# Writing out the loops of a gated delta-rule layer, and 64-column stationary operands in one merge of its triangular inverse

## The edit

All hardware loops, on all engines, are written out as Python loops, so that the head number, the semaphore counts and the addresses are constants. In steps 6 and 7 of the merge the stationary operand is cut from 128 to 64 columns, those whose results are used; the output then has 64 partitions in place of 128, and the copies that follow are the same.

```diff
             load_v(1)
             blocks_back(0)
-            with sp.Fori(0, (NK - 2) // 2) as pair:
-                for parity in range(2):
-                    body(pair * 2 + parity, True, True)
+            for n in range(NK - 2):
+                body(n, True, True)
...
                     elif step == 6:
-                        mm = pe.matmul(out_[:, i * 64:(i + 1) * 64], nmat[0:64, m], T1[0:64, m, 0:64],
+                        mm = pe.matmul(out_[64:P, i * 64:(i + 1) * 64], nmat[0:64, m, 64:P], T1[0:64, m, 0:64],
                                        start=True, stop=True)
                     else:
-                        mm = pe.matmul(out_[:, i * 64:(i + 1) * 64], Xm[64:P, m], U1[64:P, m, 64:P],
+                        mm = pe.matmul(out_[0:64, i * 64:(i + 1) * 64], Xm[64:P, m, 0:64], U1[64:P, m, 64:P],
                                        start=True, stop=True)
...
-            with pe.Fori(0, (NK - 2) // 2) as pair:
-                for parity in range(2):
-                    body(pair * 2 + parity, parity, True, True)
+            for n in range(NK - 2):
+                body(n, n % 2, True, True)
...
             gate_up(0, 0)
-            with pe.Fori(0, (FT - 2) // 4) as four:
-                for i in range(1, 5):
-                    gate_up(four * 4 + i, i % 4)
-                    down(four * 4 + (i - 1), i - 1)
+            for e in range(1, FT - 1):
+                gate_up(e, e % 4)
+                down(e - 1, (e - 1) % 4)
...
-            with a.Fori(0, FT) as e:
+            for e in range(FT):
                 for b in range(B):
...
             hidden(0, 0)
-            with d.Fori(0, (FT - 2) // 2) as pair:
-                hidden(pair * 2 + 1, 1)
-                weigh(pair * 2)
-                hidden(pair * 2 + 2, 0)
-                weigh(pair * 2 + 1)
+            for e in range(1, FT - 1):
+                hidden(e, e % 2)
+                weigh(e - 1)
```

More of the change, by code:

```diff
@@ L564, in _ @@
             mask_rows(1)
-            with po.Fori(0, (NK - 2) // 2) as pair:
-                for parity in range(2):
-                    body(pair * 2 + parity, True, True)
+            for n in range(NK - 2):
+                body(n, True, True)
             body(NK - 2, True, False)
@@ L1076, in _ @@
             decays(1, 1)
-            with a.Fori(0, (NK - 2) // 2) as pair:
-                for parity in range(2):
-                    body(pair * 2 + parity, parity, True, True)
+            for n in range(NK - 2):
+                body(n, n % 2, True, True)
             body(NK - 2, 0, True, False)
@@ L1388, in _ @@
             silu(1, 3)
-            with d.Fori(0, (NK - 2) // 2) as pair:
-                for parity in range(2):
-                    body(pair * 2 + parity, parity, True, True)
+            for n in range(NK - 2):
+                body(n, n % 2, True, True)
             body(NK - 2, 0, True, False)
```

## The program it belongs to

```
M = -tril((k_beta @ k.T) * decay, k=-1)
T = solve_triangular(eye - M, eye, lower=True)
v_new, k_cumdecay = T @ v_beta, T @ (k_beta * exp(g))
for each chunk:                       # lax.scan, state 128x128 per head
    attn = tril((q @ k.T) * decay)
    vn = v_new - k_cumdecay @ state
    out = (q * exp(g)) @ state + attn @ vn
    state = state * exp(g_last) + (k * exp(g_last - g)).T @ vn
y = x + layernorm(rms_gated(out, silu(z)) @ W_out)
out = y + layernorm(experts(layernorm(y)))   # 8 routed experts, top 2, and a shared one
```

## Baseline

| | before |
|---|---|
| time, median of 3 runs | 1746.54 us (1740.94 to 1747.7) |
| profiled execution, span | 1737.9 us |
| instructions in the span | 27724 |
| PE busy | 1513.2 us (87%), 8440 matmuls |
| PE weight loads (PEld) busy | 1207.9 us (70%) |
| DVE busy | 1237.9 us (71%) |
| ACT busy | 763.6 us (44%) |
| POOL busy | 615.1 us (35%) |
| mean granted TensorE clock | 0.928 of full speed |
| the chain that ended last | PE 66%, DVE 17%, issue 8%, POOL 6%, ACT 2% |

### Its profile

The page is one execution under the profiler, slowest core; times in us unless marked ns, Lnnn a source line. Parts: engine busy times, 40 slices in busy tenths (PEclk is TensorE's granted clock), DMA queues, the critical chain, the costliest instruction groups (busy, mean ns, idle before and its releaser), DMA issues.

```text
span 1737.9 us, 27724 instructions
## 1 busy us (share of the span) xinstructions
PE 1513.2 (87%) x8440; PEld 1207.9 (70%) x8440; DVE 1237.9 (71%) x2550; ACT 763.6 (44%) x1758; POOL 615.1 (35%) x557
## 2 busy tenths in 40 slices
PE   3659998989989998999899999999899999893996
PEld 2338686768777776868586867777686868783553
DVE  3676968686877868686868685786769696545556
ACT  1433645445454545454545455363536454441110
POOL 2234434261625242534434251524244444303000
PEclk8779999999999999999999999998999999997898
DMA  1021111011111111111102010111111110102010
GB/s 47 29 67 34 35 25 38 9 45 23 43 27 37 31 37 33 38 31 38 33 10 52 11 45 22 37 31 37 33 37 31 37 25 8 25 1 61 19 36 24
DMA packets 173321, 55.70 MB, mean 32 GB/s; under 512 B 108288, under 2 KB 173056, under 8 KB 173152
## 3 DMA queue, kind: packets, MB, share of 16 engines
q1 hardware_dynamic: 173152, 53.62, 12.9%
HBM read 46.11 MB, written 7.47 MB: 31 GB/s over the span
## 4 chain that ended last, share of the span: by engine, by line
PE 66%; DVE 17%; issue 8%; POOL 6%; ACT 2%; POOLq 0%; DMA 0%; DVEq 0%; ACTq 0%
PE bank L656 8%; PE bank L667 6%; PE bank L700 5%; PE bank L774 4%; PE bank L849 4%; PE bank L730 4%; PE bank L637 4%; DVE y L1166 3%; PE bank L632 3%; PE bank L714 3%; PE bank L630 3%; PE bank L628 3%; PE bank L626 3%; DVE prod L1232 3%; PE bank L741 3%
## 5 line engine op out<-in xcount | busy, mean ns | idle before, releaser
L1166 DVE SCALAR_TENSOR_TENSOR y<-bank,taps_v,y 128x511 f32<-128x511 f32 (+2 forms) x192 | 142.3, 747 | 78.2 <-ACT y L902 73.6
L1166 DVE SCALAR_TENSOR_TENSOR y<-bank,taps_qk,y 128x511 f32<-128x511 f32 (+2 forms) x192 | 140.6, 746 | 12.7 <-ACT y L902 8.2
L501 POOL TENSOR_TENSOR n<-nmat,merge 128x512 f32<-128x512 f32 x64 | 85.8, 1376 | 179.3 <-DVE nmat L1215 179.3
L511 POOL TENSOR_TENSOR Xm<-Xm,gz 128x512 f32<-128x512 f32 x64 | 86.0, 1354 | 164.8 <-DVE Xm L1289 157.2
L656 PE MATMUL bank<-xnT,Wv 128*128 128x512 f32 x256 | 128.5, 639 | 16.6 <-issue 15.8
L774 PE MATMUL bank<-Wo,T 128*128 128x256 f32 x512 | 136.6, 427 | 5.1 <-ACT T L1003 4.6
L1215 DVE TENSOR_TENSOR nmat<-bank,dec 128x256 f32<-128x256 f32 x128 | 48.4, 419 | 129.4 <-PE bank L700 126.5
L476 POOL TENSOR_TENSOR rr<-ss,l_consts 128x16 f32<-128x16 f32 x16 | 3.5, 221 | 370.0 <-DVE ss L1188 370.0
L667 PE MATMUL bank<-Wz,xnT 128*128 128x256 f32 x512 | 133.1, 407 | 0.0
L1232 DVE TENSOR_TENSOR prod<-ublk,nblk 128x4 f32<-128x4 f32 (+6 forms) x224 | 126.1, 563 | 6.2
L656 PE MATMUL bank<-xnT,Wqk 128*128 128x512 f32 x256 | 121.0, 599 | 9.5 <-DMA Wqk<-L_attn_W_qkvz_dram 7.9
(11 more groups left out here) (181 smaller groups left out, 3494.3 us busy)
## 6 DMA issues: line engine op xcount, KB each, us to landing
dec<-decay_rows SPq DMA_DIRECT2D x32, 512.0 KB, 5.0
Wqk<-L_attn_W_qkvz_dram SPq DMA_DIRECT2D x16, 256.0 KB, 2.8
Wv<-L_attn_W_qkvz_dram SPq DMA_DIRECT2D x16, 256.0 KB, 5.4
UT<-inv_blocks SPq DMA_DIRECT2D x256, 16.0 KB, 1.9
Wz<-L_attn_W_qkvz_dram SPq DMA_DIRECT2D x16, 256.0 KB, 3.5
Wo<-L_attn_W_out_dram SPq DMA_DIRECT2D x16, 256.0 KB, 4.2
attn<-_attn_hidden_states_dram SPq DMA_DIRECT2D x2, 1024.0 KB, 5.7
raw_blocks<-nmat SPq DMA_DIRECT2D x128, 16.0 KB, 1.7
```

The lines of the kernel that those rows point to most:

```text
L501: po.tensor_tensor(dst[:, ms], nmat[:, ms], mask[:].unsqueeze(1).to_broadcast([P, 4, P]), ALU.mult).then_inc(s["n_ready"], 1)
L511: po.tensor_tensor(core[:, ms], core[:, ms], gz[:, ms], ALU.mult).then_inc(s["x_gated"], 1)
L1166: t = d.scalar_tensor_tensor(y[:, j, back:], ring_a[j % 4][:, 0:S - back], tap_of(TAPS - 1 - back, j), y[:, j, back:], ALU.mult, ALU.add)
```

## Measured

Faster: a run takes 4.3% less time than it did.

The changed kernel took 1668.65 us (median of 4 runs, 1667.01 to 1672.26) where the kernel before took 1743.74 us (median of 4, 1737.74 to 1747.7): 75 us less, a ratio of 0.957 (95% interval 0.954 to 0.961). The profiled execution took 1669.8 us, its span is 1668.1 us, 69.8 us less than the span before.

The account below looks back on a forecast made before the run. TensorE was taken as the bound, 87% busy with 66% of the chain that ended last. From 1746.5 us it took off 36 (steps 6 and 7), 14 (wait for issue) and 2 (experts' loops): 1694 us, range 1666 to 1720.

Parts of the forecast that it names:

- a fifth off both for the recurrence: Taken off the 45 us of merge steps 6 and 7 for the recurrence's turns between VectorE and TensorE, leaving 36 us.
- the loops at 16 us: Gain from writing out loops: 14 us from the first projection's wait for issue, 2 us from the experts' small loops.
- The two steps are limited by the columns of their stationary operand: Merge steps 6 and 7: loading 128 stationary columns sets their 3.78 us; with 64 about half, 1.9 us each.
- Step 6 stands ahead of the Gram matrices and shifts everything: VectorE waits for the Gram matrices in every head, so step 6's cut of 1.9 us a head should shift everything behind.
- Step 7 gives half of its cut: Step 7 gives nothing in one head, beside VectorE's work, and most of its cut in the next: 0.9 us a head.
- The wait for issue at the end of a round goes, 14 us: A loop round's first projection waited 15.8 us for issue over the run; without branches nearly all goes, 14 us.
- The experts' loops give 2 us: TensorE is busy most of the time in the experts' small loops, so writing them out gives only 2 us.
- The longer program costs nothing in fetching: Written-out loops fetch the same instructions, reused or straight, so no other cost was expected.

## Afterwards

### Why the prediction was right, and which of its terms were not

The prediction was 1694 us (1666 to 1720), 52 us less than the 1746.5 us that it started from; the changed kernel took 1668.65 us, 75 us less (ratio 0.957, 0.954 to 0.961). The main cause is the shorter step 6 of the merge, the second the loop on TensorE. With the loops written out alone the kernel took 1708.54 us against 1740.99 us, 32 us less; with 64 columns in step 6 as well it took 1658.59 us, another 50 us less; and with 64 columns in step 7 too, which is the change, 1668.65 us. (The kernel before took 1743.74 us beside the changed kernel, 1740.99 us beside most of the others and 1748.93 us beside two of them.) The sum had put step 6 at 30 us, step 7 at 14 us more, a fifth off both for the recurrence (9 us), and the loops at 16 us. The fifth taken off was not seen, the cut of step 6 arrived in full. The gain was larger than forecast by 23 us, and the measured time lies only 3 us inside the lower end of the range. That it lies inside is partly luck: step 6 and the loops gave 36 us more than their terms, and step 7 took some of it back; with step 6 and the loops alone, 1658.59 us, the time would have been below the range.

**The two steps are limited by the columns of their stationary operand: right.** It was read from step 6 taking 3.78 us with 64 moving columns, as long as a step with 128. With 64 stationary columns the 32 records take 2.07 us, or 62 ns from record to record (683.28 to 685.28 us), where they took 3.78 us, or 116 ns (706.19 to 709.90 us). The forecast was 1.9 us. Fewer stationary columns also mean fewer partitions of the output, so which of the two carries it no run here tells apart. The Trainium skill, "TensorE: Matmul & The Clock Gate", section "LDWEIGHTS (loading the stationary operand)", says the same as a rule: the load goes by the columns of the stationary operand, P/1.2 ns, and not by its rows. An estimate by that page is 107 ns for 128 columns and 53 ns for 64; the traces show 116 ns and 62 ns in step 6, so they agree in kind.

**Step 6 stands ahead of the Gram matrices and shifts everything: right, but too small by 20 us.** The step is 1.7 us shorter in each head, and that arrives in full, 25 us. About as much again came with the clock, which the sum did not have. With 128 columns in both steps and no loops, the 49 records of step 6 and the Gram matrices took 9.05 us in one head at a mean granted clock of 0.81, and 7.37 us in a head in which it was 1.00; with 64 columns in step 6 they took 5.65 us at 1.00. In the heads 3 to 12 the clock fell there in nine of ten before that cut and in none after it, and the whole kernel's span x (1 - clock) went from 118 to 94 us. Why the shorter step keeps the clock up there stays open: the wait ahead of the transposes in front of it, 0.92 us, is the same in both.

**Step 7 gives half of its cut: wrong, up to the last head it gives nothing and rather costs.** The reading was that in every second head the path runs through step 7. But it did so only where the clock was low: in the kernel before, TensorE waited 0.7 us for `vn` in six of the heads 0 to 14, those in which the granted clock between the first solve and the local matmuls was 1.00, and was late only in the other nine, where it was 0.54 to 0.62. So wherever the clock was full, VectorE ended last already. In the changed kernel, 11.7 us pass from the start of the Gram matrices to the local matmuls of the first chunk, and in that stretch the chain runs over `nmat`, `attn`, `y` and `vd` on VectorE and not over step 7. TensorE comes 1.7 us sooner and waits that much longer, 2.59 us a head against 0.88 us in the heads at full clock with step 7 left at 128 columns. Behind the longer wait the granted clock is 0.51 for 3.5 us, and the local matmuls, which now set the time, take 2.04 us in place of 1.05 us. With step 7 left at 128 columns the clock falls beside VectorE's work or not at all: the kernel took 1658.59 us, and from head 0 to head 15 it is 1.1 us a head less. By the medians alone the cost is not certain: against their own runs of the kernel before the two are at 0.9538 and 0.9571, with overlapping intervals. In the last head, which has no Gram matrices there, the shorter step 7 gives what the sum had hoped for and more: from step 6 to the local matmuls 7.02 us at a clock of 1.00, in place of 11.62 us at 0.74.

Moving one z projection of 1.7 us into the wait tested the reading: with the short step 7 kept, the kernel took 1631.14 us (ratio 0.934, 0.929 to 0.939), the wait shrank to 0.87 us and the clock stayed at 1.00. From the Gram matrices to the first state matmuls a head then takes 14.0 us in place of 16.9 us; the projection moved into the wait is 1.7 us, and the low clock had cost about as much. So what was lost lay in this wait and in the fall behind it. A small cost of the 64-column step in itself is not excluded by this, for no kernel had the moved projection with step 7 at 128 columns. Nor does the wait bring the fall by itself: in the kernel with 64 columns and all loops kept, the same wait, 2.44 us, was followed by a clock of 1.00 in the heads 0, 2 and 10, and by the fall in the others. What else decides it stays open.

**The wait for issue at the end of a round goes, 14 us: right as a mechanism, half of the size.** The 15.8 us were all of the waits for issue ahead of this projection, six of 2.0 to 3.0 us, and all went. Left out was what stands behind five of the six: the projections that follow took 5.1 to 5.4 us there, at full clock 3.60 us, with the sixth together 8.7 us. Heads that hold an end took 96.2 us, the others 91.0 us, so that six ends cost 31 us (15.8 and 8.7 us of them here, the rest elsewhere in the heads), and the kernel with the loops written out and nothing else gained 32 us. With two rounds of six heads in place of seven of two, all registers and computed counts kept, the kernel took 1719.76 us against 1740.99 us. With the loop put back on TensorE alone, in the changed kernel, it took 1707.76 us (ratio 0.977), as much as with all engines in loops and 64 columns in both steps (1697.01 us, 0.975, on another chip). So it is the ends of rounds, on TensorE, and neither the registers nor the other engines. The Trainium skill, "Runtime: NRT & Kernel Launch", section "Instruction fetch mechanics", has a reason: where a taken branch leads to a page outside of the current window, that page must be fetched before execution goes on. The traces agree as to the place, with 2.0 to 3.9 us of wait on TensorE behind each round that is followed by another and none where the loop is left; that it is a fetch no run here shows.

**The experts' loops give 2 us: wrong.** From head 15 to the end the kernel takes 222.9 us with them and, at 128 columns, 223.0 us with them written out. That the changed kernel takes 216.8 us there is the shorter step 7 of the last head: with it left at 128 columns it is 223.6 us.

**The longer program costs nothing in fetching: right, as far as the heads show it.** Heads 1 to 12 written out, with 128 columns, take 91.3 us on average, the even heads of the loop 91.0 us, and the two instruction queues moved 1.57 MB (1.16 and 0.41) in the changed kernel against 2.08 MB (1.39 and 0.69) in the kernel before.

### What to carry to other kernels

Where a matmul's time does not follow its moving columns, as in the steps 6 and 0 here, try its stationary ones: cut those whose results nobody reads. Before shortening work on an engine, look at what ends last behind it; if that is another engine, the cut turns into a wait, and independent work has to be moved into it. Look above all at the stretches at full clock: here TensorE ended last only where its clock was low, and cutting its work there gave nothing. Where TensorE sets the time, a short stall of it, by a wait or by the end of a loop round, should be priced at up to twice its length, because the work behind it may run at half clock: here 3.2 us of stall were followed by 3.1 us of loss, though one of 2.0 us by 0.1 us only.

### What was not expected of the hardware

- Waits as short as 2.6 us on an otherwise busy TensorE were followed by a stretch of 3.5 us at a granted clock of 0.51, in each of the heads 3 to 12 of the changed kernel; a wait of 0.87 us at the same place was not. The length of the wait alone does not decide it: with 64 columns and the loops kept, a wait of 2.44 us at this place was followed by no fall in the heads 0, 2 and 10; and with the z projection moved, the wait of 2.6 us for GpSimd later in the head was followed by a lowered clock in most heads, but not in the heads of 85.1 us.
- Moving 1.7 us of TensorE's work in each head ahead of two small groups of matmuls, with the same instructions, was worth 37 us of 1669, more than the loops (32 us).
- The kernel with all heads alike falls into a fixed pattern of the clock (88.7 to 88.9 us for each of 13 heads); with loops the heads spread from 89.9 to 99.2 us.
